# Two transformer layers on one core: the first unit's maxima between the projections, gates floored by VectorE

## The edit

In the first layer the projection pieces (tile n, output chunk u; 0 and 1 are queries, 2 and 3 keys) come in a new order, those that unit 0 needs first, and use three PSUM banks in turn instead of four; the values use one bank instead of two. SyncE stores and loads unit 0's parts before it stores the other pieces. Of unit 0's 40 maxima, 24 go between the projections of tiles 2 and 3 (two after each piece and each half of the values), in a ring of two banks; the other 16 go between the gates and the late modulations. The first piece is projected before tile 1 is transposed. Flooring of the gates moves from GpSimd ahead of unit 0 to VectorE in the last unit, the multiplication of the output weights, still on GpSimd, from behind unit 0 into the last unit. Two of the three fills of ones in the key buffers move to the start.

```diff
+FIRST_ORDER = ([(0, 0), (0, 2), (0, 1), (1, 0), (1, 2), (0, 3), (1, 1), (1, 3)]
+               + [(n, u) for n in range(2, NTILE) for u in range(4)])
+Q_BANKS = 3
+FIRST_RING = [5, 7]
+def maxima_at(n, step):
+    first = 2 * (6 * (n - EARLY) + step)
+    return range(first, first + 2) if n >= EARLY else ()
+OVERLAPPED = 2 * 6 * (NTILE - NTILE // B)
...
@@ SyncE
+                if L == 0:
+                    store_parts(0, (0, 2))
+                    store_parts(1, (0, 2))
+                    stored_first((0, 2))
+                    load(0, 0)
+                    store_parts(0, (1, 3))
+                    store_parts(1, (1, 3))
+                    sp.wait_ge(s["ld"], LOADED)
+                    load(1, 1)
+                    stored_first((1, 3))
+                    store_parts(2)
+                    store_parts(3)
...
@@ TensorE
+            def project_first(n, u):
+                s, p = S[0], piece(0, n, u)
+                pe.wait_ge(s["p_hT"], CH * (n + 1))
+                if p >= Q_BANKS:
+                    pe.wait_ge(s["q_rest"], p - Q_BANKS + 1)
+                for k in range(CH):
+                    mm = pe.matmul(ps[:, 2 + p % Q_BANKS, :], w0[:, k, P * u:P * (u + 1)], hT[:, n % 2, k, :],
+                                   start=(k == 0), stop=(k == CH - 1))
+                mm.then_inc(s["q_mm"], 1)
...
+                    if L == 0 and 2 * n + j:
+                        pe.wait_ge(s["v_ev"], 2 * n + j)
...
-                            mm = pe.matmul(ps[:, 6 + j, t * D:t * D + v_n],
+                            mm = pe.matmul(ps[:, 6 + j * L, t * D:t * D + v_n],
...
-                pe.wait_ge(wo_ready, 2 * B)
+                pe.wait_ge(wo_ready, L * B + n // 2 + 1)
...
+                    for p, (n, u) in enumerate(FIRST_ORDER):
+                        if p == piece(0, 1, 0):
+                            turn_in(1)
+                        project_first(n, u)
+                        first_maxima(n, u)
+                        if u == QU[0] - 1:
+                            for j in range(2):
+                                project_v(0, n, (j,))
+                                first_maxima(n, QU[0] + j)
+                            if n + 2 < NTILE:
+                                turn_in(n + 2)
...
+                    for i in range(OVERLAPPED, NTASK):
+                        after = i - OVERLAPPED
+                        use_bank(0, 0, 0, 0, i, i)
+                        if after < len(gates):
+                            gate(*gates[after])
+                        elif after < len(gates) + len(late) // 2:
+                            for g in late[2 * (after - len(gates)):2 * (after - len(gates)) + 2]:
+                                mm = modulation(*g, 0)
...
@@ ScalarE
+                    for p, (n, u) in enumerate(FIRST_ORDER):
+                        if p == piece(0, 1, 0):
+                            features(0, "p", 1, 0)
+                        high(n, u)
+                        if p:
+                            middle(0, *FIRST_ORDER[p - 1])
+                        if u == QU[0] - 1:
+                            values_in(0, n)
+                            if n + 2 < NTILE:
+                                features(0, "p", n + 2, 0)
...
@@ VectorE
+            def floor_gate(i):
+                sign, size = gtmp[:, 0, :], gtmp[:, 1, :]
+                g = graw_mod[:, i].rearrange("p g d -> p (g d)")
+                own.step(dve.tensor_scalar(sign, g, 0.0, 2.0, ALU.is_ge, ALU.mult))
+                own.step(dve.tensor_scalar(sign, sign, -1.0, None, ALU.add))
+                own.step(dve.tensor_tensor(size, g, sign, ALU.mult))
+                own.step(dve.scalar_tensor_tensor(out=graw_mod[:, i, 0, :], in0=size[:, 0:D], scalar=0.25, in1=sign[:, 0:D],
+                                                  op0=ALU.max, op1=ALU.mult))
+                own.step(dve.scalar_tensor_tensor(out=gb[:, i // B, i % B, :], in0=size[:, D:], scalar=0.25, in1=sign[:, D:],
+                                                  op0=ALU.max, op1=ALU.mult))
+                dve.sem_inc(gates_ready, 1)
...
+                    if L == 0 and last and k == 0:
+                        dve.wait_ge(gate_out, 2 * B)
+                        for i in range(2 * B):
+                            floor_gate(i)
...
@@ GpSimd
-                    own.step(pool.tensor_scalar(sign, g, 0.0, -0.5, ALU.is_ge, ALU.add))
-                    own.step(pool.tensor_tensor(size, g, sign, ALU.mult))
-                    own.step(pool.tensor_scalar(size, size, 0.125, 4.0, ALU.max, ALU.mult))
-                    own.step(pool.tensor_tensor(graw_mod[:, i, 0, :], size[:, 0:D], sign[:, 0:D], ALU.mult))
-                    own.step(pool.tensor_tensor(gb[:, i // B, i % B, :], size[:, D:], sign[:, D:], ALU.mult))
...
+                    if L == 0 and last and k in GATE_WEIGHT_AT:
+                        for i in range(B * GATE_WEIGHT_AT[k], B * (GATE_WEIGHT_AT[k] + 1)):
+                            gate_weight(i)
```

More of the change, by code:

```diff
@@ L158, in uses_before, with ring_bank @@
     return NTASK if isinstance(unit, int) and unit == 0 else unit * USES + NTASK - 1
-def ring_bank(before, n):
+def ring_bank(L, before, n):
+    if L == 0 and isinstance(before, int) and before == 0:
+        return FIRST_RING[n % len(FIRST_RING)]
     return 1 + ((before if isinstance(before, int) else NTASK - 1) + n) % BANKS
@@ L391, in _, with store_parts @@
                     sp.dma_start(rope[:, 1, :], rope_sin).then_inc(rope_in, 16)
-                def store_parts(n):
+                def store_parts(n, pieces=range(QU[L])):
                     b, half, rows = n // QH, n % QH, GROUP * DK
-                    for u in range(QU[L]):
-                        sp.wait_ge(s["q_parts"], QU[L] * n + u + 1)
+                    for u in pieces:
+                        sp.wait_ge(s["q_parts"], piece(L, n, u) + 1)
                         if u < 2:
@@ L434, in rows_out, with stored_first @@
                                          mpart[:, half, part, :]).then_inc(s[f"mr{half}"], 16)
[L436 to L446, removed]
+                def stored_first(pieces):
+                    for n in range(2):
+                        for u in pieces:
+                            sp.wait_ge(s["q_out"][n][u], OUT[u])
+                if L == 0:
[10 more added lines that the diff above has]
+                    store_parts(3)
+                else:
+                    store_parts(0)
+                    store_parts(1)
+                    stored_first(range(QU[L]))
+                    load(0, 0)
+                    store_parts(2)
+                    store_parts(3)
+                    sp.wait_ge(s["ld"], LOADED)
+                    load(1, 1)
                 rows_out(0, 0)
@@ L506, in _, with gate @@
             pe.wait_ge(consts, 1)
[L508 to L516, removed]
+            def gate(L, b, i):
+                for k in range(CH):
+                    mm = pe.matmul(ps[:, GATE_BANK[2 * L + b], i * D:(i + 1) * D], csb[:, L, k, b, :],
+                                   modulation_weights(L, (GA, GB)[i], k), start=(k == 0), stop=(k == CH - 1))
+                if i:
+                    mm.then_inc(gate_mm, 1)
             def group_sums(i):
@@ L584, in use_bank @@
                 s = S[L]
-                bank = ring_bank(before, n)
-                if not (isinstance(before, int) and before + n < BANKS):
-                    pe.wait_ge(s["mx_red"], before + n + 1 - BANKS)
+                bank = ring_bank(L, before, n)
+                banks = len(FIRST_RING) if L == 0 and isinstance(before, int) and before == 0 else BANKS
+                if not (isinstance(before, int) and before + n < banks):
+                    pe.wait_ge(s["mx_red"], before + n + 1 - banks)
                 if isinstance(unit, int) and unit == UNITS - 1 and what[0] == "out":
@@ L778, in _ @@
+                    pe.wait_ge(s["q_rest"], QU[0] * NTILE)
+                    pe.wait_ge(s["v_ev"], 2 * NTILE)
                     pe.wait_ge(wm_rest, 16)
                     pe.wait_ge(wm_in[1], 16)
[L780 to L793, removed]
+                    pe.wait_ge(csb_ready, 1)
+                    gates = [(L_, b, i) for L_ in range(2) for b in range(B) for i in range(2)]
+                    late = [(L_, i, c) for L_, i in ((0, 2), (0, 3), (1, 0), (1, 1), (1, 2), (1, 3)) for c in range(CH)]
@@ new lines, in _ @@
+                    for i in range(OVERLAPPED, NTASK):
+                        after = i - OVERLAPPED
+                        use_bank(0, 0, 0, 0, i, i)
+                        if after < len(gates):
[3 more added lines that the diff above has]
+                                mm = modulation(*g, 0)
+                            if after == len(gates) + len(late) // 2 - 1:
+                                mm.then_inc(mod_mm, 1)
@@ L794, in _ @@
+                    pe.wait_ge(s["mx_red"], NTASK)
                     pe.wait_ge(gate_out, 2 * B)
```

(129 more changed lines are left out.)

130 lines of the change are left out of this document (51 added, 79 removed).

## The program it belongs to

```python
mod = (_silu(L0_c) @ L0_wmod).reshape(L0_c.shape[0], 6, 1, -1)
sa, ca, ga, sb, cb, gb = (mod[:, 0], mod[:, 1], mod[:, 2], mod[:, 3], mod[:, 4], mod[:, 5])
ga = (2 * (ga >= 0) - 1) * jnp.maximum(jnp.abs(ga), 0.25)
gb = (2 * (gb >= 0) - 1) * jnp.maximum(jnp.abs(gb), 0.25)
h = _layernorm(x, axis=-1) * (1 + ca) + sa
x = x + ga * _L0_attn_ref(h, L0_attn_w_qkv, L0_attn_w_out)
...
# attention:
qkv = x @ w_qkv                      # q, k, v: 16 heads of 16
q = q / scale
scores = jnp.einsum('bqhd,bkhd->bhqk', q, k)
scores = jnp.where(causal_mask[None, None], scores, NEG)
attn = jax.nn.softmax(scores, axis=-1)
out = jnp.einsum('bhqk,bkhd->bqhd', attn, v).reshape(b, s, HIDDEN)
return out @ w_out
```

## Baseline

| | |
|---|---|
| median of 3 runs | 1003.87 us (1002.75 to 1004.81) |
| the profiled execution, its own time | 1003.02 us |
| its span in the profile | 1001.3 us |
| mean granted TensorE clock | 0.938 |
| TensorE busy | 886.2 us (89%) |
| VectorE busy | 741.7 us (74%) |
| ScalarE busy | 481.3 us (48%) |
| GpSimd busy | 326.2 us (33%) |

### One profiled run, no edit

One profiled execution on the slowest core, in us unless ns is written; L12 is line 12 of the kernel. 1 busy time (PEld: TensorE's weight loads), 2 busy tenths in 40 slices (PEclk: granted clock), 3 DMA queues, 4 the chain that ended last, 5 costly groups with the idle time before them and its releaser, 6 DMA issues. The chain is left out here.

```text
span 1001.3 us, 17810 instructions
## 1 busy us (share of the span) xinstructions
PE 886.2 (89%) x5079; PEld 467.0 (47%) x5084; DVE 741.7 (74%) x1807; ACT 481.3 (48%) x706; POOL 326.2 (33%) x476
## 2 busy tenths in 40 slices
PE   5998999999999977879889479999999999588895
PEld 3665433334443453636546223333334334467775
DVE  6739898989986657373458888898988875567664
ACT  2540666666666533122123415666666666265442
POOL 1349142221222105444614511221122223034355
PEclk9995899999999999899999757999999999899998
DMA  8494542355500061000001533101111000000001
GB/s 299 120 205 54 66 55 41 36 64 64 64 0 2 1 226 42 1 0 1 0 1 40 118 79 42 33 18 34 42 40 40 1 1 1 1 0 1 22 22 43
DMA packets 43863, 48.06 MB, mean 48 GB/s; under 512 B 8096, under 2 KB 37920, under 8 KB 43552
## 3 DMA queue, kind: packets, MB, share of 16 engines
q1 hardware_dynamic: 43808, 47.35, 22.6%
HBM read 34.61 MB, written 12.32 MB: 47 GB/s over the span
## 5 line engine op out<-in xcount | busy, mean ns | idle before, releaser
L935 ACT ACTIVATE shared<-ps 128x1024 f32<-128x1024 f32 (+3 forms) x384 | 297.3, 811 | 170.3 <-PE ps L629 167.6
L613 PE MATMUL ps<-ks_a,qs_a 96*128 96x512 bf16 (+3 forms) x768 | 230.6, 353 | 20.7 <-ACT vall_a L921 9.8
L1139 DVE TENSOR_REDUCE mraw<-ps 128x1 f32<-128x512 f32 (+2 forms) x352 | 228.0, 681 | 26.8 <-PE ps L618 17.9
L1463 POOL TENSOR_SCALAR_AFFINE_SELECT shared<-shared 128x256 f32<-128x256 f32 x256 | 102.9, 408 | 393.2 <-ACT shared L935 390.0
L629 PE MATMUL ps<-qs_a,ks_a 99*128 99x512 bf16 (+3 forms) x768 | 181.0, 329 | 4.8 <-DVEq L1078 3.5
L647 PE MATMUL ps<-shared,vbuf 128*32 128x512 f32 (+3 forms) x1536 | 163.2, 498 | 1.4 <-POOL shared L1463 0.5
L613 PEld LDWEIGHTS ps<-ks_a,qs_a 96*128 96x128 bf16 x768 | 71.0, 102 | 192.0 <-DVE mraw L1139 88.6
L1136 DVE CUSTOM_DVE_ANT_0 ps<-ps,causal 128x384 f32<-128x384 f32 (+1 forms) x256 | 152.5, 652 | 5.8 <-PE ps L613 4.2
L712 PE MATMUL ps<-hT,qs_a 128*128 128x512 f32 x192 | 92.5, 632 | 14.6 <-DVE shared L1320 14.4
L629 PEld LDWEIGHTS ps<-qs_a,ks_a 99*128 99x128 bf16 x768 | 64.3, 98 | 71.3 <-ACT shared L935 43.0
L716 PE MATMUL ps<-hp,gu1r 128*128 128x512 f32 x256 | 65.3, 412 | 14.4 <-DVE qs_a L1372 7.3
(11 more groups left out here) (152 smaller groups left out, 1156.0 us busy)
## 6 DMA issues: line engine op xcount, KB each, us to landing
qs_a<-q_parts SPq DMA_DIRECT2D x96, 128.0 KB, 3.8
ks_a<-k_parts SPq DMA_DIRECT2D x48, 128.0 KB, 5.9
q_parts<-shared SPq DMA_DIRECT2D x16, 192.0 KB, 2.8
q_parts<-attn_a SPq DMA_DIRECT2D x16, 192.0 KB, 2.8
xres<-in_x SPq DMA_DIRECT2D x4, 512.0 KB, 8.6
ks_a<-in_guT SPq DMA_DIRECT2D x1, 2048.0 KB, 11.5
out<-xres SPq DMA_DIRECT2D x4, 512.0 KB, 3.0
shared<-in_wmod SPq DMA_DIRECT2D x1, 1536.0 KB, 14.9
```

What stands on the lines that cost most here:

```text
L613: mm = pe.matmul(ps[:, bank, n * j:n * (j + 1)], qs[0:M_ROW, slot, half, h, P * q:P * (q + 1)], ks[0:M_ROW, slot, 0 if L else h, at:at + n ...
L935: act.activation(prob[:, k % RING, 2 * pair:2 * pair + 2, 0:TILE - off], ps[:, 4 + 2 * pair:6 + 2 * pair, 0:TILE - off], ACT.Exp).then_inc ...
L1139: dve.tensor_reduce(mraw[:, int(kind == "tail"), heads[0]:heads[-1] + 1, half * KT + q], ps[:, bank, 0:m * len(heads)].rearrange("p (h k) ...
L1463: pool.affine_select(out=v, in_=v, compare_op=ALU.is_ge, fill=0.0, base=0, pattern=[[0, 2], [1, P]], channel_multiplier=-1).then_inc(s["dg ...
```

## On the chip

New time over old: 1.0042, so close to no change.

The changed kernel took 1008.39 us (median of 5 runs, 1005.19 to 1009.98) against 1003.87 us (1002.75 to 1004.81): 0.42% slower, ratio 1.0042 with a 95% interval of 1.0022 to 1.0062. Its profiled execution took 1005.19 us with a span of 1003.4 us and was the fastest of the five, so the trace shows about 2 us of a difference that is 4.5 us in the medians.

What follows compares the result with a forecast made beforehand. VectorE was taken as the limit between 70 and 95 us, ahead of unit 0's attention. 15 + 4 - 13 = 6 us, 3 more from GpSimd, under 1 lost in the last unit: about 8 us less, 995.5 us, range 989 to 1001.5.

Steps and rivals of the forecast that it cites:

- the forecast 8 us: Whole kernel: 6 us less ahead of unit 0's attention, 3 us from GpSimd's work, under 1 lost in the last unit.
- The loads arrive just in time (1 us): Before the early maxima: unit 0's loads, issued about ten microseconds sooner than 51.40, arrive just in time, costing 1 us.
- 15 us less behind the projections: Gates, late modulations and 16 remaining maxima share 16 us together, where gates and maxima took 31: 15 us less.
- 13 us more in and around the projections, 4 us back at their start: Projections: early maxima 5, ring bank waits 4, single values bank 3, loads 1; up to 4 us back at the start.
- The 4 us at the start: First projection no longer waits for the second tile's input: up to 4 us back, of 4.00 idle at 17.13.
- The single bank for the values: In the projections, values share one bank, costing 3 us.
- 5 + 4 us: Inside the projections, TensorE does the early maxima (5 us) and waits for two ring banks (4 us).
- GpSimd's floors out of units 0 and 1: 3 us: GpSimd's gate flooring and weights no longer run beside units 0 and 1: 3 us gained.
- in the last unit TensorE loses under 1 us: Last unit: four gates need some 10 us on VectorE, its addition moves by 2 us and TensorE by under 1.
- The other way that I named: Projections: pieces become engine handshakes, clock falls to 0.50, tiles 2 and 3 take 20 us more, about 1012 us; slower 0.07.

## Afterwards

### Why the prediction was wrong

The forecast was 995.5 us and faster; it came out 1008.39 us against 1003.87, 0.42% slower.

**The main cause.** The first maxima need unit 0's queries and keys, which go through DRAM, and these arrived too late. The load was issued at 38.34 us and was there at 52.88, TensorE was ready at 48.47: it stood 4.41 us, and the next piece ran at a granted clock of 0.52 and took 3.63 us instead of 1.88. With nothing changed but the order of VectorE's work, so that the last piece that the load needs is not held up by another tile's statistics, the data came 1.94 us sooner, the clock did not fall, the attention started at 101.11 instead of 104.82, and the kernel took 1002.82 us against 1005.03 for the kernel before in the same session, 0.18% faster. The ratio goes from 1.0042 to 0.9982, which is 0.6%, by a few moved lines. Of these 6 us the two traces show 3.7, at the start of the attention. The trace shows what had held the piece up: VectorE's remainder of the last key piece (32.42) stood behind the statistics of tile 2.

```profile
27.82 0.69 DVE L1234 SCALAR_TENSOR_TENSOR attn_a<-ps,attn_a 128x512 f32<-128x512 f32 x1 [2.18 <-ACT attn_a L1012]
28.43 1.06 DVE L1158 TENSOR_SCALAR rs_t<-mv 128x4 f32<-128x4 f32 x1
...
30.12 1.08 DVE L1144 SCALAR_TENSOR_TENSOR rstd<-rs_t,rstd 128x4 f32<-128x4 f32 x1
...
32.42 0.69 DVE L1234 SCALAR_TENSOR_TENSOR attn_a<-ps,qs_a 128x512 f32<-128x512 f32 x1
```

With the statistics behind it, the same remainder starts 3.00 us sooner:

```profile
29.42 0.69 DVE L1234 SCALAR_TENSOR_TENSOR attn_a<-ps,qs_a 128x512 f32<-128x512 f32 x1 [1.02 <-ACT qs_a L1012]
```

This explains why the change was slower and not the whole miss. The load made late is about half of it; the other half is that the new order gains little even with the load in time. Flooring the gates in the last unit, with the first stage left alone, took 0.9983 of the kernel before, and the whole change with the sooner load 0.9982: what is left of the forecast 8 us is about what the floors give by themselves.

**"The loads arrive just in time (1 us)": the step that failed.** I took the start of the issue and TensorE's progress, and gave the transfer no time of its own worth naming. From first issue to arrival it is 14.5 us, of which the twelve issues take the first 5.5. In the kernel before the load has from 51.40 to 70.69 before the first maximum needs it, behind the fourth tile's projections and the gates, so no wait in its trace showed that length. The term was 1 us and measured 4.41, or 6.2 with the slow piece.

**"15 us less behind the projections": right in size, by luck.** From the end of the projections to the attention it was 38.7 us before and 23.0 after, 15.7 less. I took 31 us before and estimated 16 after. The 31 are the time from the end of the gates to the attention (101.53 - 70.8) and leave out the gates that the 16 were to hold; both figures were some 7 us short, and the errors cancel.

**"13 us more in and around the projections, 4 us back at their start": wrong.** The projections end 19.0 us later, where my sum made it 9. Of the 10 us of difference the load and the slow piece behind it are 5.2, and tiles 0 and 1 are 5.6; the early maxima came out 0.7 below my figure.

- The 4 us at the start did not come. The first piece starts 4.03 us sooner, but it and its two neighbours take 7.73 us where three later ones take 5.42. Then TensorE waits 1.67 us for tile 1's input, which is no longer made ahead. The fourth piece starts at 25.1; by the pace of the kernel before it started there at about 24.9 (18.86 plus 7.79 less one piece of 1.75). The slow piece lies in a stretch in which TensorE works at half its later pace, up to about 20 us in both kernels, so a first piece that starts sooner spends more of its work at that pace. What sets the pace there is open; the granted clock in the profile is 1.00.
- The single bank for the values costs what I gave it, 3 us (2.8 of waits), but in tiles 0 and 1. The longer of the two waits (2.07 us) falls to 0.69 with the statistics of tile 2 moved, so it too hung on VectorE's order. Without the mixing the bank costs more: a kernel in the new order with all maxima behind the projections took 1016.24 us, and with two banks for the values 1008.86 us; its projections ended 8.0 us sooner.
- Up to the first piece of tile 2 it is in sum 4.6 us more (46.59 against 42.02), where 3 for the bank less 4 for the start made 1 us less.
- The early maxima and their waits, for which I gave 5 + 4 us, were right: tiles 2 and 3 take 14.5 us more than before (35.3 against 20.8), and without the load's wait and the slow piece that is 8.3 us, of which 1.1 are waits for a ring bank.

By itself the new order, with its narrower banks, is a loss of 14.1 us at the start of the attention, and the mixing wins 10.8 us of it back; 3.3 us stay, and that is what the trace shows (104.82 against 101.53).

**"GpSimd's floors out of units 0 and 1: 3 us" and "in the last unit TensorE loses under 1 us": both mis-sized.** From the start of the attention to the turned first half of the maxima that are made in unit 1 (TensorE, 146.79 us, before 144.86) the changed kernel takes 41.97 us, before 43.33: 1.4 us less. In the last unit VectorE needs 14.3 us for the floors and not 10, and its addition moves by 6.3 us and not 2. While GpSimd multiplies the output weights, an operation of 0.43 us takes 1.38. From the last maxima to the output projection behind the unit it is 40.5 us against 37.5, 3.0 us more. Of these, 2.0 come back in the feed-forward network, where TensorE waits less for VectorE and the clock stands at half at other places; this was not forecast. In the kernel before, moving the floors and the multiplication alone gave 1001.65 us against 1003.9: a gain of 0.17%. With the new order, leaving them on GpSimd took 1022.21 us. The gates are then ready so late that GpSimd floors them until 123.22 us, and TensorE stands 8.74 us in unit 0, which needs masks from GpSimd. So this part of the change is not what made it slower.

**The other way that I named** (handshakes between the engines, the clock at half through tiles 2 and 3, 1012 us) was nearest in time, with 4 us too many, by the wrong mechanism: from 57.2 to 82.2 us the clock is 1.00 and TensorE busy for 23.83 of 25.00 us. The half clock came behind one wait of 4.41 us and lasted 3.5 us.

**What stays open.** With the maxima begun three pieces later the wait for the load vanished too, and the kernel still took 1007.62 us, with the attention at 105.49: the stage behind grew by 6.7 us. So the wait is not a cost that can be taken out alone; the load must come sooner while the maxima keep their place. A load that arrives with no wait at all while the maxima keep their place was not tried, nor a run that leaves tile 1's input where it was. The trace of the changed kernel comes from its fastest execution; the other four were 2.6 to 4.8 us longer, with a mean clock of 0.940 to 0.943 instead of 0.949, and where their clock fell is not seen. The ten executions with the sooner load all have 0.945 to 0.950. So some 2.4 of the 6 us between the two kernels lie in executions that no trace shows; where is open.

### What to carry to other kernels

Before work is moved ahead into an earlier stage, follow its input back, with the transfer's full time from first issue to arrival: an input that had slack in the old order shows no wait there, and gets one in the new. Then look at the in-order queue of every engine on that chain; a few small operations for a later tile, put in front of the one piece that the chain needs, decided the sign here. And run the parts of a change one by one: here the floors, the smaller part by the forecast, give about all of the gain. A bank taken from one use for another must be priced by the engine that empties it, in each stage that uses it.

### What the runs showed of the hardware

VectorE's small operations took longer where they ran beside GpSimd: the 128x4 operations of the statistics take 0.16 us each, and 1.06 and 1.08 us at 28.43 and 30.12 us, where they begin beside one of GpSimd's 1.16 us subtractions; in the last unit 0.43 became 1.38. The subtractions of the changed kernel:

```profile
28.31 1.16 POOL L1648 TENSOR_TENSOR shared<-shared 128x512 bf16<-128x512 f32 x1 [3.37 <-ACT shared L994]
30.03 1.16 POOL L1648 TENSOR_TENSOR attn_a<-attn_a 128x512 bf16<-128x512 f32 x1 [0.56 <-ACT attn_a L994]
```

The Trainium skill, page "SBUF — State Buffer", section "SBUF: two separate sides", says that VectorE, in a mode that uses two ports or with two inputs in SBUF, and GpSimd share a pair of ports, which one of them holds for a whole instruction while the other waits. The trace agrees: the two longer ones end within 0.02 us of GpSimd's operation beside them (29.49 and 29.47, 31.20 and 31.19).

The clock fell to 0.52 behind one idle stretch of 4.41 us, and the wait's price rose by 1.75 us; behind one of 2.23 us it stayed at 1.00. It also falls with no such stretch before it: with the maxima begun three pieces later it goes to 0.71 from 90.0 to 92.5 us, where TensorE is busy for all of the 2.50 us, and is 0.50 behind that.

The granted clock of the profile does not show everything. Up to about 20 us TensorE works at half pace in the kernel before and in the changed one, at a granted clock of 1.00; in the other kernels measured here this ends between 19.4 and 23.2 us. In the changed kernel's first projections the weight loads, one for each matmul, are 0.86 us apart and then 0.43:

```profile
18.37 0.34 PEld L603 LDWEIGHTS ps<-hT,w 128*128 128x128 f32 x1 [0.52 <-issue]
19.23 0.34 PEld L603 LDWEIGHTS ps<-hT,w 128*128 128x128 f32 x1 [0.52 <-issue]
19.82 0.19 PEld L603 LDWEIGHTS ps<-hT,w 128*128 128x128 f32 x1 [0.25 <-issue]
20.25 0.19 PEld L603 LDWEIGHTS ps<-hT,w 128*128 128x128 f32 x1 [0.24 <-issue]
```
